# Issuing the context products between the two groups of scores, and scaling older context between the two clips

**Profile.** One profiled execution on the slowest core, in us unless ns is written; L12 is line 12 of the kernel. 1 busy time (PEld: TensorE's weight loads), 2 busy tenths in 40 slices (PEclk: granted clock), 3 DMA queues, 4 the chain that ended last, 5 costly groups with the idle time before them and its releaser, 6 DMA issues. The chain is left out here.

```text
span 1029.2 us, 23280 instructions
## 1 busy us (share of the span) xinstructions
PE 853.9 (83%) x6326; PEld 560.7 (54%) x6326; DVE 722.3 (70%) x1891; ACT 647.2 (63%) x1306; POOL 610.0 (59%) x635
## 2 busy tenths in 40 slices
PE   2169999989889889789889899863199999899996
PEld 1024445434435434334344443342199999899996
DVE  2157888798698698598788778852466777576764
ACT  3358698677677777767768756721065566556653
POOL 2303375358668658747857857677554555465554
PEclk9669999999999999999999999975599999999999
DMA  5863303404404404402411420251454343333331
GB/s 168 204 136 82 83 22 83 103 27 116 126 22 121 126 22 121 128 23 73 121 56 50 130 69 32 72 172 56 124 131 125 104 110 89 97 103 110 97 110 34
DMA packets 82127, 97.14 MB, mean 94 GB/s; under 512 B 14639, under 2 KB 65466, under 8 KB 82000
## 3 DMA queue, kind: packets, MB, share of 16 engines
q1 hardware_dynamic: 70512, 71.66, 27.6%
q0 software_dynamic: 10048, 22.18, 6.7%
q10 hardware_dynamic: 1440, 1.78, 0.6%
HBM read 40.90 MB, written 25.98 MB: 65 GB/s over the span
## 5 line engine op out<-in xcount | busy, mean ns | idle before, releaser
L648 DVE SCALAR_TENSOR_TENSOR probs<-ps_s,cap 128x1024 f32<-128x1024 f32 x256 | 304.3, 1214 | 70.6 <-PE ps_s L413 46.6
L499 ACT ACTIVATE probs<-probs 128x1024 f32<-128x1024 f32 x256 | 262.5, 1052 | 69.7 <-DVE probs L648 68.5
L1157 ACT ACTIVATE hidT<-ps_h,b_now 128x128 f32<-128x128 f32 x568 | 162.3, 369 | 111.8 <-PE ps_h L1117 70.7
L413 PE MATMUL ps_s<-q_stack,k_stack 128*128 128x512 f32 x512 | 168.1, 445 | 49.8 <-DMA k_stack<-ctx_n 28.5
L896 POOL TENSOR_TENSOR ctx_n<-ctx_n,prod 128x512 f32<-128x512 f32 x112 | 145.1, 1295 | 44.6 <-DVE prod L670 40.1
L1117 PE MATMUL ps_h<-xT,w_now 128*128 128x128 f32 x1136 | 151.8, 277 | 3.8 <-DVE xT L1176 3.8
L1127 PE MATMUL ps_y<-probs,hidT 128*128 x1136 | 151.2, 276 | 0.1
L1117 PEld LDWEIGHTS ps_h<-xT,w_now 128*128 128x128 f32 x1136 | 139.8, 194 | 4.0 <-DVE xT L1176 4.0
L423 PE MATMUL ps_c<-probs,v_sb 128*32 128x512 f32 x1024 | 141.3, 625 | 0.5 <-ACT ctx_sb L505 0.5
L432 PE MATMUL ps_d<-probs,place 128*32 128x512 f32 x1024 | 135.2, 600 | 7.1 <-ACT den_sb L511 7.1
L1127 PEld LDWEIGHTS ps_y<-probs,hidT 128*128 128x128 f32 x1136 | 138.7, 193 | 0.7 <-issue 0.6
(11 more groups left out here) (136 smaller groups left out, 1034.8 us busy)
## 6 DMA issues: line engine op xcount, KB each, us to landing
q_stack<-part SPq DMA_DIRECT2D x128, 128.0 KB
k_stack<-part SPq DMA_DIRECT2D x112, 128.0 KB
rows<-sorted_scratch SPq DMA_DIRECT2D x71, 129.0 KB, 2.1
rows<-sorted_scratch SPq DMA_DIRECT2D x71, 65.0 KB, 1.9
rows<-mid_scratch SPq DMA_DIRECT2D x71, 64.0 KB, 2.2
x_in<-x_dram SPq DMA_DIRECT2D x8, 512.0 KB, 4.0
x_res<-x_dram SPq DMA_DIRECT2D x8, 512.0 KB, 5.1
xy<-adjT_dram SPq DMA_DIRECT2D x6, 512.0 KB, 4.1
```

The costliest lines, as they stand in the source:

```text
L413: last = pe.matmul(ps_s[hp][:, n, :], k_stack[par][:, h, j * P:(j + 1) * P], q_stack[par][:, h, half * NQ:(half + 1) * NQ], start=True, st ...
L499: act.activation(buf, buf, ACT.Exp).then_inc(probs_ready, 1)
L648: dve.scalar_tensor_tensor(out=probs[:, u % RING, 2 * hp:2 * hp + 2, :], in0=ps_s[hp][:, :, :], scalar=-CLIP, in1=c, op0=ALU.max, op1=ALU. ...
L1157: act.activation(hidT[:, n % 2, m, :], ps_h[n % 2][m // 2][:, m % 2 * P:m % 2 * P + P], ACT.Gelu, bias=b1_now[:, n % 4, m:m + 1]).then_inc ...
```

**Old kernel.**

| what | value |
|---|---|
| median of 3 runs | 1032.21 us (1030.24 to 1035.22) |
| the profiled execution's own time | 1031.25 us |
| its span in the trace | 1029.2 us |
| PE busy | 853.9 us (83%) |
| DVE busy | 722.3 us (70%) |
| ACT busy | 647.2 us (63%) |
| POOL busy | 610.0 us (59%) |

**Task.**

```python
q, k, v = heads(x_n @ Wq.T + bq), heads(x_n @ Wk.T + bk), heads(x_n @ Wv.T + bv)   # x_n = layernorm(x)
scores = einsum('bhnd,bhjcd->bhnjc', q, k_chunks) / sqrt(32)
scores = where(mask == 0, -10, clip(scores, -10, 10))
ctx = einsum('bhnjc,bhjcd->bhnd', softmax(scores, axis=-1), v_chunks)   # softmax per chunk of 128 keys
x = x + layernorm(ctx @ Wo.T + bo + x_n) * gamma + beta
y = layernorm(x)
top_w, top_i = top_k(y @ Wg + bg, 2)
x = x + sum over the two experts e of softmax(top_w)[e] * (gelu(y @ W1[e] + b1[e]) @ W2[e] + b2[e])
```

**Change tried.** In each step of PE's program the four context products of two units earlier are issued after the first group of scores, where before they came after the second group. In each step of DVE's program the scaling of the context of eight units earlier is issued after the first clip, where before it came ahead of it. No instruction is added or removed, and no wait or buffer is changed.

```diff
--- before.py
+++ after.py
@@ -460,10 +460,10 @@
                     bb, u = before(b, s, 2)
                     if not tail:
                         scores(b, par, s, 0)
+                    if lagged(b, s, 2, first, tail):
+                        context(bb, par if s >= 2 else 1 - par, u)
                     if not tail:
                         scores(b, par, s, 1)
-                    if lagged(b, s, 2, first, tail):
-                        context(bb, par if s >= 2 else 1 - par, u)
                     if lagged(b, s, 2, first, tail):
                         denominators(bb, u)
                     if s % GROUP == 3 and lagged(b, s, 7, first, tail):
@@ -764,10 +764,10 @@
 
             def body(b, par, first=False, last=False, tail=False):
                 for s in range(UNITS):
+                    if not tail:
+                        clip(b, s, 0)
                     if lagged(b, s, 8, first, tail):
                         scale(before(b, s, 8)[0], par if s >= 8 else 1 - par, before(b, s, 8)[1])
-                    if not tail:
-                        clip(b, s, 0)
                     if s - 1 in PIECES:
                         kind, half = PIECES[s - 1]
                         if runs(kind, b, first, last, tail) and kind in ("v", "wo", "rank"):
```

**Outcome.** The kernel now needs 2.0% more time.

The changed kernel takes 1052.86 us (median of 4 runs, 1049.95 to 1054.37) against 1032.02 us for the kernel before in the same comparison: a ratio of 1.0195 with a 95% interval of 1.0161 to 1.0229. It is slower by about 20.8 us. The profiled execution took 1054.37 us with a span of 1052.3 us. Nearly all of the loss lies in the attention: from the first scores to the last denominators the trace before shows 617.7 us (57.6 to 675.3), the trace after 638.0 us (58.5 to 696.4). TensorE's granted clock does not explain it: it is 0.937 of full speed over the run in both, and from 80 us to the end of the attention the traces' clock records show the lower of its two levels (1.2 in place of 2.4 GHz) for 20.5 us before and for 17.1 us after.

What follows compares the result with a forecast made beforehand. The prediction took PE as nearest to full in the attention's steady part, busy 387 of 440 us. Covered clip waits of 15 us, less 5 and less 1, gave a 9 us gain: 1023 us, between 1010 and 1034.

Steps and rivals of the forecast that it cites:

- No work is added or removed.: Attention, all engines: the change only reorders instructions, so only PE's idle 53 us in the steady stretch can be won.
- the context products cover nearly all waits for a clip: PE before second scores: 1.10 us of ready context products fill 10.4 us of clip waits, worth 15.4 us over 128 units.
- The transposes wait for the scaling too, but three PE groups lie between.: PE's transposes after DVE's later scaling: three PE groups in between were set against that wait; no size of its own given.
- waits for the reciprocal would grow by 3 to 5 us: PE waiting for DVE's reciprocal, up to 0.68 us later one step in four: 3 to 5 us more over the attention.
- The strongest way to slower: Scaling between clips delays 32 reciprocals by 0.68 us, 22 us, PE waits for half: 1043 us; slower by over 0.5%: 0.16.
- Its second half: Part of the forecast's 1043 us case: the covered clip waits only move to PE's transposes; no separate size.
- The hope that the wait for the normalised rows would shrink: First clip and exponential start up to 0.68 us earlier when DVE is behind, shortening this 11.3 us wait a little.

**Why the prediction was wrong.**

The forecast was 1023 us in a range of 1010 to 1034; the kernel took 1052.86 us. The direction was wrong. The main cause of the loss is that PE's own work grew: each step now goes twice from the scores, on the whole array, to products on 32 columns, and twice back, where it went once and once back, and that costs 0.33 to 0.34 us in every step in which PE never waits (3.81 to 4.14 us in step 13 of the 16 steps of a sample). In the attention PE's busy time rose by 33.7 us (552.5 to 586.2) and its idle time fell by 13.4. With PE's order changed alone the kernel took 1046.04 us against 1031.72, 14.3 us slower, without a new wait. The second cause is the scaling between the clips: with DVE's order changed alone the kernel took 1043.43 us, 11.7 us slower: PE waited 17.0 us longer for the scaling from 240 to 680 us, other waits shrank, and its idle time in the attention rose by 6.8 us. Together they cost 20.8 us, less than the sum of 26.0.

- "No work is added or removed." This step failed first and most. The same 6,326 matmul records ran, but PE's busy time over the run went from 853.9 to 889.9 us. The forecast took PE's time for a unit, one of the 128 steps of the attention, as fixed under a new order and gave it no term, and it isn't fixed: from start to start the four groups usually take 2.963 us in the old order and 3.298 us in the new one, 0.335 us more, 43 us over 128 units if each paid in full. With PE's order changed alone the kernel lost 14.3 us of the 43; PE's idle time in the attention was 20.1 us shorter there (65.2 to 45.1).
- That it is the change of form, and not the split of the scores, was measured. With transposes on the whole array put between the two groups of scores in place of the context, a step without waits took 3.81 us, as before. With the scores left whole and transposes put between the context and the denominators, both on 32 columns, it took 4.10 us. In the trace of the changed kernel the weight loads stand still for 0.36 or 0.84 us ahead of each change of form, and the first matmul of the new group starts together with its load; between two groups on the whole array there is no such gap. The Trainium skill states a rule that fits, on the page TensorEngine Tiling (Array Packing), section Key Properties: "Changing tiling mode (not just tile) drains the TensorE". The traces are in line with it, with 0.28 to 0.34 us for one more change there and back; that this time is a drain they do not show by itself.
- That the context products cover nearly all waits for a clip was right: 10.4 us of waiting in 440 us became 0.2 us. But these waits stood almost all in two of a sample's 16 steps, worth 15 us over the attention, and every step pays for the cover: PE's busy time there rose by 33.7 us.
- "The transposes wait for the scaling too, but three PE groups lie between." This step failed. The distance in groups does not tell how late DVE is when the step begins. After the steps with layer norm statistics or expert slots DVE is behind, and with a clip of 1.21 us ahead of the scaling PE reached the transposes first: 2.0 us of such waits became 11.9 us in 440 us, and 19.0 us with DVE's order changed alone.
- That waits for the reciprocal would grow by 3 to 5 us was wrong in sign: they fell from 7.1 to 4.9 us. The strongest way to slower that the forecast named, late reciprocals and 1043 us, was thus not the way in which the time was lost. Its second half, that waits would move to the transposes, came true in another form: their waits for the scaling, not for the reciprocal, grew by 9.9 us in 440 us. The hope that the wait for the normalised rows would shrink did not come true either: it was 1.88 us in a sample before and after.
- A price of PE's is not yet a loss of time. The order with transposes between context and denominators also pays in the steps where PE never waits (4.10 us against 3.81, and 4.14 with PE's order of the change alone), and yet the kernel took 1033.74 us with it, against 1046.04 with PE's order of the change alone. In the attention its busy time was 24.9 us above that of the kernel before, and shorter waits took 23.7 us back; with PE's order of the change it was 32.6 us, and 20.1 us came back. Part of the difference is the lower price, part the clock: in the attention after its first 20 us TensorE ran at the lower of its two levels for 10.2 us in the one and for 17.1 us in the other. By an estimate from these figures 0.04 us a step over 128 steps are 5 us, and 6.9 us less at half the clock are 3 us. The price was thus shown in the steps without waits; how much of it reaches the end depends on which waits the same order shortens, and which of them matter was not tried one by one.

**What to carry to other kernels.**

Before a filler is put into a wait of PE, look at the form of what stands on either side: products on the whole array can be interleaved with each other here at no price, even float32 with float32r, but a pair of scores cut off by products on 32 columns cost 0.33 us in each step, and the waits that it filled stood in two steps of 16. An operation moved behind another on an engine that is "mostly idle" has to be checked at the steps where that engine comes late, not at the average step. A step in which the bottleneck engine never waits, timed from start to start in both traces, shows the price of an order in one look.

**What the runs showed that was not expected.**

- Leaving the whole array for 32 columns and coming back once more a step costs PE 0.28 us (transposes between context and denominators) to 0.335 us (context between scores), with nothing in the busy time of the context itself (98.0 us for 712 matmul records before, 97.0 us for 696 after).
- Full-array float32 transposes between float32r scores cost nothing: 3.81 us for the step with and without them in between.
- Less idle time of PE did not mean a shorter time, nor more busy time a longer one: PE's idle time in the attention fell from 65.2 to 51.8 us in the kernel that is 20.8 us slower, and its busy time rose from 552.5 to 577.4 us in the kernel that is 0.2% slower, the one with transposes between context and denominators.
- TensorE's clock differed between orders at the same place: after PE's idle time in step 14 of a sample's 16 (1.9 us) the granted clock in the first 3 us of the next step was 0.50 to 0.65 of full speed in three of seven samples with PE's order of the change alone, and 1.00 in all seven with transposes between context and denominators (after 1.8 us). Without a wait in it that step took 5.88 us at full clock and 7.44 us where the clock stood at 0.65. Why it fell in some samples and not in others is open.
